# Eight layers on one core: weights and features laid out by the host, 4-bit weights scaled on GpSimd

## The diff under test

The host lays the inputs out in a new function, `layouts`: weights transposed or joined, x also by features, the 4-bit integers as 32-bit floats. The kernel then loads them as they are used.

- Linear attention: x by features comes in four DMAs on SP ahead of `x_tok`, the weights in five on ACT's queue. Nine jobs of a high part (ACT) and a low part (DVE) read SBUF directly; PE starts after two of them, and first does 14 blank matmuls. The loops over q run by halves of the tokens.
- Golden, top-8 and differential attention lose their small transposes, and several of their loads become one.
- Latent attention loses its 16 transposes and their copies. Into its SP queue, between the staging of pairs 0 and 1 and that of pair 2, goes the load of the four-bit stage: 12 DMAs. POOL centres and scales a quarter of the up weights after its staging of each of pairs 2 to 5.
- Four-bit: the up weights come ready. PE first does four low-rank products, DVE adds them to the scaled weights ahead of the closing. The nine blank matmuls are gone. Eight low-rank products for the down weights stand between the projection and the closing's transposes, and the 16 jobs follow without a part between them. POOL makes the low parts of the up weights, and centres and scales the down weights; DVE adds their low-rank part after the closing.
- Ternary: the 36 transposes and their copies are gone; DVE's quantisation writes the operands itself; two memsets fewer.

The core of the diff:

```diff
+    def load(self, sp):
+        src, t = self.env.src, self.t
+        W = lambda n: src[f"L2_ffn_{n}"]
+        up_q, up_scale = self.up_parts()
+        sp.dma_start(up_q, W("w_up_q").rearrange("(c p) h -> p c h", p=P)).then_inc(self.sem["up_loaded"], 16)
+        per = P // self.BLOCK
+        for c in range(DC):
+            for j in range(per):
+                sp.dma_start(up_scale[j * self.BLOCK:(j + 1) * self.BLOCK, c, :],
+                             W("w_up_scale")[c * per + j].partition_broadcast(self.BLOCK)).then_inc(self.sem["up_loaded"], 16)
+        sp.dma_start(t["wo_t"][:], src["L2_attn_W_o"].rearrange("(c p) d -> p c d", p=P)).then_inc(self.sem["wo_loaded"], 16)
...
+    def scale_up(self, pool, j):
+
+        up_q, up_scale = self.up_parts()
+        part = (slice(None), j // 2, slice(j % 2 * HALF, (j % 2 + 1) * HALF))
+        if j == 0:
+            pool.wait_ge(self.sem["up_loaded"], 5 * 16)
+        self.nc.gpsimd.tensor_scalar(up_q[part], up_q[part], 7.5, None, ALU.subtract).then_inc(self.sem["up_centred"], 1)
+        pool.wait_ge(self.sem["up_centred"], j + 1)
+        self.nc.gpsimd.tensor_tensor(up_q[part], up_q[part], up_scale[part], ALU.mult).then_inc(self.sem["up_scaled"], 1)
...
+                feat = src["L0_attn_x_feat"].rearrange("(c p) t -> p c t", p=P)
+                for half in range(2):
+                    for c in range(DC):
+                        sp.dma_start(env.x_feat[:, c, half_cols(half)], feat[:, c, half_cols(half)]).then_inc(feat_loaded[half], 16)
                 sp.dma_start(x_tok[:], src["L0_attn_x"].rearrange("b (t p) d -> p (b t) d", p=P)).then_inc(x_loaded, 16)
-                for i, n in enumerate(names):
-                    sp.dma_start(w_nat[:, i], src[n].rearrange("(c p) d -> p c d", p=P)).then_inc(w_loaded[i // 2], 16)
                 if nxt:
                     nxt.load(sp)
...
+                pe.wait_ge(blanked, 1)
+                for _ in range(14):
+                    nc.tensor.matmul(bank[7], env.blank[:, 0:P], env.blank[:], start=True, stop=True)
...
                 for j in range(4):
-                    m, half = j // 2, j % 2
+                    half, m = j // 2, j % 2
                     if j >= 2:
                         pe.wait_ge(q_read, j - 1)
                     for c in range(DC):
+                        pe.wait_ge(part_low, 2 * c + 2 if half == 0 else 2 * DC + c + 1)
                         last = product3(nc, bank[j % 2][:], w_parts(c, slice(m * P, (m + 1) * P)),
                                         x_parts(c, slice(half * HALF, (half + 1) * HALF)), start=c == 0, stop=c == 1)
                     last.then_inc(q_made, 1)
...
                     stage_k(sp, 1, half_cols(half), second_staged if half == 0 else staged[1])
+                nxt.load(sp)
                 for p in range(2, PAIRS):
                     sp.wait_ge(scores_made, (p - 1) * PUNITS * QT)
                     stage_k(sp, p, slice(0, T), staged[p % 2])
...
                     stage_q(pool, p, 0, slice(0, T), q_staged[p % 2])
                     stage_q(pool, p, 1, slice(0, T), q_staged[p % 2])
+                    if p < 6:
+                        nxt.scale_up(pool, p - 2)
...
+                pool.wait_ge(down_loaded, 48)
+                for j in range(4):
+                    q = flat(down_q[down_part(j)])
+                    nc.gpsimd.tensor_scalar(q, q, 7.5, None, ALU.subtract).then_inc(down_centred, 1)
+                    pool.wait_ge(down_centred, j + 1)
+                    nc.gpsimd.tensor_tensor(q, q, flat(down_scale[down_part(j)]), ALU.mult).then_inc(down_scaled, 1)
...
-                def up_part(j):
-                    c, hh = up_parts[j]
-                    nc.tensor.matmul(bank[j], up_at[:, c * P:(c + 1) * P], up_b[:, hh * 512:(hh + 1) * 512], start=True, stop=False)
-                    for i in range(4):
-                        last = nc.tensor.matmul(bank[j][:, i * P:(i + 1) * P], up_nat[:, 4 * hh + i, c * P:(c + 1) * P],
-                                                ident[:], start=False, stop=i == 3)
-                    last.then_inc(w_made, 1)
-
-                def down_part(j):
-                    pe.wait_ge(up_split, j + 1)
-                    for i in range(2):
-                        hc, cols = 2 * j + i, bank[j][:, i * D:(i + 1) * D]
-                        nc.tensor.matmul(cols, down_at[:, hc * P:(hc + 1) * P], down_b[:], start=True, stop=False)
-                        for c in range(DC):
-                            last = nc.tensor.matmul(cols[:, c * P:(c + 1) * P], down_nat[:, c, hc * P:(hc + 1) * P],
-                                                    ident[:], start=False, stop=c == DC - 1)
...
+                pe.wait_ge(pre.sem["small_loaded"], 6 * 16)
+                for j in range(4):
+                    nc.tensor.matmul(bank[j], up_at[:, j // 2 * P:(j // 2 + 1) * P], up_b[:, j % 2 * HALF:(j % 2 + 1) * HALF],
+                                     start=True, stop=True).then_inc(up_lora_made, 1)
                 pe.wait_ge(cleared, 1)
                 for b in range(4, 8):
                     nc.tensor.matmul(bank[b], env.identb[:], zeros[:], start=True, stop=False)
...
-                keep_busy(nc, env, bank[0], 9)
...
+                for hc in range(HC):
+                    if hc % 2 == 0:
+                        pe.wait_ge(up_made, hc // 2 + 1)
+                    last = nc.tensor.matmul(bank[hc // 2][:, hc % 2 * D:(hc % 2 + 1) * D], down_at[:, hc * P:(hc + 1) * P], down_b[:],
+                                            start=True, stop=True)
+                    if hc % 2:
+                        last.then_inc(down_lora_made, 1)
                 close.tensor(pe, waiting=False)
...
-                    if j == UP_SECOND:
-                        up_part(2)
-                        up_part(3)
-                    if j == DOWN_FIRST:
-                        pe.wait_ge(dequantised, 2)
-                        down_part(0)
-                        down_part(1)
-                    if j == DOWN_SECOND:
-                        down_part(2)
...
+                up_deq = pre.up_parts()[0]
+                dve.wait_ge(pre.sem["up_scaled"], 4)
+                for j in range(4):
+                    dve.wait_ge(up_lora_made, j + 1)
+                    nc.vector.tensor_tensor(up_w[up_part(j)], bank[j], up_deq[up_part(j)], ALU.add).then_inc(up_made, 1)
...
-                    nc.vector.scalar_tensor_tensor(flat[i], flat[i], thr[:, i, 1:2], above[:, 0:n], ALU.is_lt,
+                    nc.vector.scalar_tensor_tensor(quantised_to[i], flat[i], thr[:, i, 1:2], above[:, 0:n], ALU.is_lt,
                                                    ALU.subtract).then_inc(quantised, 1)
-                    dve.wait_ge(quantised, i + 1)
...
-                for n in range(FIRST_JOBS):
-                    transpose_weights(n)
-                pe.wait_ge(w_read, FIRST_JOBS)
+                pe.wait_ge(quantised, 2)
                 for j in range(2 * HC):
-                    if j == HC:
-                        for n in range(FIRST_JOBS, len(w_jobs)):
-                            transpose_weights(n)
                     hc, half, s = j // 2, j % 2, j % 2
```

483 lines of the change are left out of this document (167 added, 316 removed).

## What the kernel has to compute

```python
x = _layernorm(x + layer(x))
```

```python
def dequant4bit(q, scale):                      # blocks of 64 inputs share a scale
    return (q.astype(jnp.float32) - 7.5) * jnp.repeat(scale, BLOCK, axis=1)
w_up = dequant4bit(w_up_q, w_up_scale).T
x2 = relu(x1 @ w_up + b_up + x1 @ w_up_lora_a @ w_up_lora_b)
y2 = x2 @ w_down + b_down + x2 @ w_down_lora_a @ w_down_lora_b
```

```python
def _quantize(w):                               # ternary
    gamma = jnp.mean(jnp.abs(w))
    return jnp.clip(jnp.round(w / (gamma + EPS)), -1.0, 1.0)
hidden = sigmoid(x @ _quantize(w1).T) * (x @ _quantize(w2).T)
out = hidden @ _quantize(w3).T
```

## Baseline

| | us |
|---|---|
| median of 3 runs | 1663.61 |
| lowest and highest | 1662.15, 1666.36 |
| span of the profiled execution | 1661.7 |

### One profiled run, no edit

The page is one execution under the profiler, slowest core; times in us unless marked ns, Lnnn a source line. Parts: engine busy times, 40 slices in busy tenths (PEclk is TensorE's granted clock), DMA queues, the critical chain, the costliest instruction groups (busy, mean ns, idle before and its releaser), DMA issues. The chain is left out here.

```text
span 1661.7 us, 27835 instructions
## 1 busy us (share of the span) xinstructions
PE 1530.6 (92%) x9776; PEld 1270.2 (76%) x9791; DVE 1053.4 (63%) x2015; ACT 870.0 (52%) x1952; POOL 486.7 (29%) x555
## 2 busy tenths in 40 slices
PE   7899989999999999999798879889999999997987
PEld 6678878788789788887566557768888888876956
DVE  2565456566565544445668642578888888887965
ACT  3343336565465333333567544366666666665634
POOL 0045435254243064554734032111111111102300
PEclk9899999999999899999899979999999999998999
DMA  4131110000001363310454130100000000001000
GB/s 126 51 122 51 51 51 20 19 0 19 0 0 40 118 157 104 101 52 1 63 62 63 18 78 1 55 20 20 10 9 19 19 9 14 15 1 53 2 1 26
DMA packets 76228, 68.24 MB, mean 41 GB/s; under 512 B 32176, under 2 KB 67208, under 8 KB 76144
## 3 DMA queue, kind: packets, MB, share of 16 engines
q1 hardware_dynamic: 71568, 62.73, 14.0%
q0 software_dynamic: 4448, 4.14, 2.2%
q10 hardware_dynamic: 128, 0.26, 0.1%
HBM read 56.46 MB, written 1.21 MB: 35 GB/s over the span
## 5 line engine op out<-in xcount | busy, mean ns | idle before, releaser
L2548 ACT ACTIVATE diff_att_probs<-psum,diff_att_neg_max 128x512 f32<-128x512 f32 x256 | 174.5, 696 | 28.0 <-DVE diff_att_neg_max L2612 28.0
L2612 DVE TENSOR_REDUCE diff_att_neg_max<-psum 128x2 f32<-128x1024 f32 x128 | 153.3, 1219 | 26.4 <-PE psum L2438 26.3
L1411 POOL TENSOR_TENSOR gqa_att_probs<-gqa_att_probs,gqa_att_inv_sum 128x128 f32<-128x128 f32 (+3 forms) x128 | 88.3, 722 | 159.8 <-DVE gqa_att_inv_sum L1545 159.8
L2459 PE MATMUL psum<-x_feat,diff_att_mixed_t 128*128 128x128 f32 x1024 | 125.9, 277 | 0.9 <-ACT diff_att_mixed_t L2554 0.8
L2459 PEld LDWEIGHTS psum<-x_feat,diff_att_mixed_t 128*128 128x128 f32 x1024 | 122.8, 193 | 4.4 <-issue 1.9
L498 POOL TENSOR_TENSOR ahead_w_hi<-ahead_w,ahead_zeros 128x512 fp32r<-128x512 f32 x16 | 16.6, 1041 | 275.7 <-DMA ahead_w<-in_L_attn_Wv 275.7
L1506 ACT ACTIVATE gqa_att_probs<-psum,gqa_att_neg_max 128x128 f32<-128x128 f32 (+3 forms) x128 | 66.5, 526 | 55.2 <-DVE gqa_att_neg_max L1539 55.2
L1023 POOL TENSOR_TENSOR top_scaled<-top_scaled,top_wb 128x512 f32<-128x512 f32 x48 | 65.6, 1374 | 84.5 <-DVE top_scaled L998 79.7
L2624 DVE SCALAR_TENSOR_TENSOR diff_att_mixed<-diff_att_probs,diff_att_ratio 128x512 f32<-128x512 f32 x128 | 87.8, 749 | 1.1
L1819 POOL DMA_DIRECT2D mla_att_q_own<-mla_att_parts x136 | 67.3, 504 | 57.4 <-PE psum L1911 55.0
L998 DVE TENSOR_TENSOR top_scaled<-top_gate,psum 128x512 f32<-128x512 f32 x48 | 32.9, 687 | 78.7 <-PE psum L101 56.5
(11 more groups left out here) (537 smaller groups left out, 4899.6 us busy)
## 6 DMA issues: line engine op xcount, KB each, us to landing
top_wb<-top_w_dram SPq DMA_DIRECT2D x16, 384.0 KB, 3.9
golden_wb<-golden_w_dram SPq DMA_DIRECT2D x8, 512.0 KB, 4.9
top_wb<-top_w_dram SPq DMA_DIRECT2D x16, 256.0 KB, 4.2
mla_att_q_own<-mla_att_parts POOLq DMA_DIRECT2D x104, 32.0 KB, 3.6
ahead_w_nat<-in_L_ffn_w SPq DMA_DIRECT2D x16, 192.0 KB, 3.1
ahead_w_nat<-in_L_ffn_v SPq DMA_DIRECT2D x16, 192.0 KB, 4.3
top_down_w<-in_L_ffn_w SPq DMA_DIRECT2D x1, 3072.0 KB, 11.7
mla_att_k_feat<-mla_att_parts SPq DMA_DIRECT2D x48, 64.0 KB, 5.1
```

The lines of the kernel that those rows point to most:

```text
L1411: last = nc.gpsimd.tensor_tensor(tile, tile, inv_sum[:, s, qt:qt + 1].to_broadcast([P, (qt + 1) * P]), ALU.mult)
L2459: last = nc.tensor.matmul(bank[6][:, qt * P:(qt + 1) * P], mixed_t[:, u % 2, kt, qt * P:(qt + 1) * P], v_tok[:, head, b * QT + kt, :], sta ...
L2548: last = nc.scalar.activation(probs[:, qt, m, :], bank[2 * (qt % 2) + m], ACT.Exp, bias=neg_max[:, qt, m:m + 1], accum_out=row_sum[:, qt, ...
L2612: nc.vector.tensor_reduce(neg_max[:, qt, :], psum[:, 2 * (qt % 2):2 * (qt % 2) + 2, :], AX.X, ALU.max, negate=True).then_inc(maxed, 1)
```

## Measured

The edit saved 1.6% of the run time.

The changed kernel takes 1636.58 us, median of 4 runs (1634.75 to 1638.15), against 1662.88 for the kernel before, median of 4 (1662.13 to 1666.36). The ratio is 0.9839, with a 95% interval from 0.9827 to 0.985. The profiled execution of the changed kernel is the slowest of its four: its time is 1638.15, its span 1636.3.

A forecast was written before the change was run, and what follows sets the result against it. It took PE, busy 92% of the span, to bound the kernel. Its terms, -8.3 + 0.8 - 0.6 + 1.2 - 16 - 4.8 = -27.7, took 1663.6 to 1636 us; range 1622 to 1651 for 8 in 10.

The forecast's parts named there:

- Linear attention, -8.3: Start of kernel: without transposes, k and v's products start at 15.1 us instead of 23.4; gain 8.3, bounds 6 to 10.3.
- rival C: Start: loads share transfer time fully and land together near 9.5; k and v at 17.9, term -5.5, 1639 us; chance 0.07.
- Golden, +0.8: Golden experts: removing hidden transposes gains 0, but PE idles and products may run longer at half clock; 0 to 1.7 lost.
- Top-8, -0.6: Top-8 experts: two small transposes and ACT's copy ahead of the router's products go; -0.6, between 0 and -1.
- Ternary, -4.8: Ternary stage: products need DVE alone, -3.6, and the middle's transposes go, 1.23; -4.8, between -3 and -6.5.
- Latent attention, +1.2: Latent attention: 16 front transposes gone, -1.8; SP's 12 loads make pair 2's scores wait, 3.0; sum +1.2.
- Rival D: Latent attention: SP's loads hold pair 2's staging, PE waits 44 us; slower than before, 1677 us; chance 0.06.
- Four-bit, -16: Four-bit stage: blocks gone, first job +0.3, jobs' half-speed stretches -1.7; -16 taken, ends -11 and -20.
- The three blocks: Four-bit stage: low-rank and identity matmuls among the 16 jobs, with PE busy throughout; all 14.05 us go.
- rival B: Four-bit: low-rank products raise the clock, projection done by 975, jobs start warm; term -21, 1631 us; chance 0.14.
- Rival A: Four-bit: low-rank products stay at half clock through the closing, jobs start 6 us later; term -10, 1642 us; chance 0.18.
- Differential attention, 0: Differential attention: two transposes ahead of 16 blank matmuls go, covered by those; 0, or 0.3 gained without them.

The follow-up runs named there:

- e4: Changed kernel with POOL instead of ACT issuing the eight pieces of pair 1's q in latent attention: 1636.32 us.
- e6: Changed kernel with each of the four-bit stage's low-rank products for the down weights issued twice: 1640.47 us.
- e1: Changed kernel with seven blank matmuls in the golden stage where the 12 removed transposes were: 1638.35 us.
- u1: Changed kernel with nine blank matmuls put back ahead of the four-bit stage's projection: 1639.78 us.
- b1: Changed kernel with seven blanks in golden, the four-bit load first in latent attention's SP queue, up low-rank products at latent attention's end: 1626.29 us.
- e7: Changed kernel without the 14 warm-up matmuls at the start of linear attention: 1636.80 us.

## Review

### Why the prediction was right, point by point

The time, 1636 against 1636.58, was right, and the sum of -27.7 against -26.3 (medians) nearly so. The terms are less right than the sum, and errors of both signs cancelled. The ends of the terms, added up, give 1624 to 1651 and not the 1626 to 1646 that the prediction calls its own range; the result lies in the middle of either.

- **Linear attention, -8.3.** k and v came 8.9 earlier (forecast 15.1, measured 14.51), within the bounds; the loads did not share time fully as rival C had it (17.9). Another 1.5 came at the stage's end, where the clock was at half for 3.4 us instead of 6.8: not foreseen, and not the change's own, since executions with 6.8 us at half there take 66.1 to 66.6.
- **Golden, +0.8.** The forecast's mechanism is there: PE idles 3.07 us, and the first products, to 79.6, run at half (0.80 for the first). In the one of the nine executions whose router ran at full clock the stage costs +0.84, as forecast. The mean over nine is +4.3, since the router itself ran at half in eight. The mis-sized term is this one: the forecast looked at the clock behind the router and not in it.
- **Top-8, -0.6:** measured -0.9. **Ternary, -4.8:** -5.3, with PE's first product 0.06 us behind DVE's second quantisation (within 0.3 had been forecast).
- **Latent attention, +1.2.** The first scores came 1.70 earlier in the stage (forecast 1.8). SP's 12 issues took 8.1 us (809.32 to 817.44; forecast 7.1). The step that failed is where the wait stands: forecast at pair 2, 3.0 us, and the result has none there. It lost at two other places. At unit 4 the front's gain was gone: PE paused 3.05 us longer than before (7.65 against 4.60), because ACT's issues, which no step of the prediction held, end 37.9 us into the stage (38.3 before). At unit 5 came the new 2.51, and the scores of units 5 and 6 ran at half clock. e4 shows that pair 2's wait was there, hidden behind the earlier pauses. Over seven executions the stage's sum is +1.4. Rival D (a pause above 10 us) did not come.
- **Four-bit, -16.** Measured -20.0, at the far end of the term's range. The three blocks are gone whole, 14.05. The first job moved -1.6 instead of +0.3: the low-rank products took 7.16, not 8.3, and the projection, which took 7.5 (forecast 7.3), was done at 974.8 instead of 979. And the jobs lost 4.3 more than the blocks, 18.35 in all, from 42.6 to 24.24, where 1.7 had been allowed: they started at half for two matmuls only, where the jobs before had 14 slow ones at their beginning and 7 behind the second block. The step of the forecast that failed is the clock of the jobs. The size is that of rival B, and so are the end of the projection (975 there) and the warm jobs; its mechanism is not, since the low-rank products ran at 0.50 and the projection began there. Rival A is refuted: the low-rank products did stay at half, and the down products ran at half for most of their time, but the closing hid the latter (979.40 against 979.47, and e6).
- **Differential attention, 0.** Measured +2.8, and the work differs by two transposes only. The clock was at half for 3.4 us at 28.8 us into the stage, where it was full before, and for 6.8 instead of 3.4 in the last head (from 438 us into the stage). Other executions of the change lie at 535.8 to 538.4 (e1: 541.1). In the two where the stretches at half fall as in the kernel before (u1, b1) the stage takes 536.1 and 535.8, so 0.6 to 0.9 is left for the change or for chance, and the rest goes with the clock. A term that no step of the prediction held.

The misses were -2.1 (linear), -0.3, -4.0 (four-bit) and -0.5 (ternary) on one side, +4.1 (golden), +2.4 (latent) and +2.8 (differential) on the other, most of them with the clock, latent attention's with its waits too. That they cancel to +2.4 is luck: either side alone would have given some 1629 or 1645 us, both still in the range of 1622 to 1651.

### What to carry to other kernels

Weights that the host can lay out should not be turned on chip when the turning stands between PE's products: blocks on PE with nothing beside them (14 us here) come back whole, while transposes beside a slower engine come back as nothing. When a load is put into a queue, look for the transfers that other engines have under way at the time, not only at what stands behind the load in its own queue; and look for engines that issue DMAs between their computing, since ACT stood still for some 9 us with the load or without. Of two waits in a row the first hides the second, and taking both away paid most. Where single stages are worth some us, compare the stages of several executions, because one stage moved by 3 to 5 us between executions that differ in nothing there.

### What the runs showed of the hardware

**The clock fell while PE was busy.** A window of the kernel before, in the low-rank products and the products with the identity at the four-bit stage's front:

```profile
976.80:983.70 6.90, 6.90 (x25) 5.17 (x26) 1.89 (x8) 2.83 (x8) 0.00 (x0) 0.51 0.01 2
```

PE was busy for all 6.90 us, at a clock of 0.51; 1.2 us ahead of the window it had paused for 1.15. The changed kernel has a case without a pause: the clock fell at 977.3, in the down products, behind a projection at full clock (the windows above: 0.97, then 0.50); in e6, with twice as many, it stayed at half up to 986.1, in the first job. In the router's products it fell 0.9 us after they began, behind a pause of 1.22. The prediction had looked for half clock only after PE has paused.

**Two forms on DVE took longer beside POOL, with their operands in SBUF.** The low parts of the golden stage's low-rank factors, by form, in the changed kernel, and DVE's normalisation in the four-bit stage:

```profile
L1332 DVE TENSOR_TENSOR golden_at_parts<-ahead_lora_at,golden_at_parts 64x512 fp32r<-64x512 f32 x3 | 4.7, 1635 | 1.2 <-ACT golden_at_parts L1251 1.2
...
L166 DVE TENSOR_SCALAR x_tok<-x_tok,q_up_moments,q_up_rstd 128x256 f32<-128x256 f32 x4 | 4.2, 1088 | 0.0
```

The same two in the kernel before:

```profile
L1337 DVE TENSOR_TENSOR golden_at_parts<-psum,golden_at_parts 64x512 fp32r<-64x512 f32 x3 | 1.9, 690 | 1.2 <-ACT golden_at_parts L1256 1.2
...
L166 DVE TENSOR_SCALAR x_tok<-x_tok,q_up_moments,q_up_rstd 128x256 f32<-128x256 f32 x4 | 1.5, 406 | 0.0
```

The change moved the first one's source from PSUM to SBUF, and its mean went from 690 to 1635 ns; the first of the three took 3.53 us and ended 0.55 after POOL's pass beside it (77.22 to 80.75), and the two behind it, with POOL idle, took 0.68 and 0.69. In the kernel before the same pass of POOL stood beside all three (85.14 to 88.69), and with the source in PSUM they took 0.69 each. This group is what e1's PE waits for. The second form is unchanged, but now stands beside POOL's scaling: 406 to 1088 ns. The Trainium skill, "GPSIMD Engine Reference", section "1. Specifications", says that POOL shares its SBUF interfaces with VectorE and names instructions with two SBUF inputs among those that contend: the trace agrees for the first form, which has two, with these numbers. The second has one tensor there, so this does not speak of it. The prediction costed neither. In the changed kernel they were nearly off the path: PE waited 0.28 us for the second form at 981.77, and 0 to 0.9 us for the first in the executions with neither blanks nor transposes there; e1 shows that the first is next in line.

**Issuing DMAs holds an engine up.** ACT's eight pieces of q took 8.7 to 9.9 us to issue in the eleven traces where ACT issues them, 0.63 to 3.24 each, where the median of SP's pieces of k was 0.59. The new load is not what lengthens them: they took 9.85 in the kernel before, which has no such load there. In both kernels SP and POOL were issuing for part of that time; what made single ones long was not tested.

**The granted clock before its first change tells nothing.** In e7 the windows give 1.00 from the start, while the first matmuls go at 0.43 us each, the pace of half speed, up to 13.6 us, where the trace has its first change.
